# Residual rows added by the matrix engine behind the output projection, projections in halves, layer norm and router pieces placed anew

## What was changed

The residual rows are added in PSUM: `project_out` has one more matmul per tile, the identity against the rows of `x`, in the same accumulation. The layer norm then reads `Q_BANK` where it read `resid`, and the VectorE addition is gone. The query projection goes out in halves in units (0, 0) and (0, 1), the projection of values and that of keys apart in units (2, 0) and (2, 1), the output projection per tile in units (1, 2) and (1, 3). VectorE's normalisation, layer norm and router pieces stand in other units, and two products with the ranks become one instruction.

```diff
...
 FIN_STEPS = 18
 NO_ROW = 1 << 20
-LN_STEPS = 10
+LN_STEPS = 9
 GATE_STEPS = 24
 F_DEEP = 4
...
         LOGITS = KV_BANK[:, SEQ + P:SEQ + P + 2 * EXPERTS]
         RANKS = [KV_BANK[:, SEQ + P + EXPERTS * (2 + t):SEQ + P + EXPERTS * (3 + t)] for t in range(2)]
+        BOTH_RANKS = KV_BANK[:, SEQ + P + EXPERTS * 2:SEQ + P + EXPERTS * 4]
         SCORES = [S_BANK[0], S_BANK[1], S_BANK[2], S_BANK[1]]
         DOWN = [O_BANK, S_BANK[2]]
...
 
             def load_xn(b, par):
-                need(sp, ln_step, LN_STEPS * (b - 2) + 1)
+                need(sp, wo_done, b - 1)
                 sp.dma_start(xn[par], x[bass.ds(b * SEQ, SEQ), :].rearrange("(t p) d -> p t d", p=P)
                              ).then_inc(xn_loaded[par], 16)
...
         @block.tensor
         def _(pe):
-            def project_q(b, par, h):
+            def project_q(b, par, h, halves=(0, 1)):
                 pe.wait_ge(xt_loaded[par], 16 * (h + 1))
                 need(pe, q_hi_ready, b)
                 need(pe, q_lo_ready, b - 2)
                 need(pe, x1t_copied, b - 3)
-                for m in range(2):
+                for m in halves:
                     for c in range(KC):
                         last = pe.matmul(Q_BANK[:, SEQ * m:SEQ * m + SEQ], wq_sb[:, c, P * m:P * m + P],
                                          xt[par][:, c, :], start=(c == 0), stop=(c == KC - 1))
-                last.then_inc(q_projected, 1)
-
-            def project_kv(b, par, of_v, of_k):
+                if m == 1:
+                    last.then_inc(q_projected, 1)
+
+            def project_kv(b, par, of_v, of_k, ends):
 
                 need(pe, k_lo_ready, b + 1)
...
                             last = pe.matmul(KV_BANK[:, at:at + GROUPS * HD], xt[par][:, c, P * t:P * t + P],
                                              wv_sb[:, c, :], start=(c == 0), stop=(c == KC - 1))
-                    if not of_k:
-                        last.then_inc(kv_projected, 1)
                 if of_k:
                     for c in range(KC):
                         last = pe.matmul(KV_BANK[:, 0:SEQ], wk_sb[:, c, :], xt[1 - par][:, c, :],
                                          start=(c == 0), stop=(c == KC - 1))
+                if ends:
                     last.then_inc(kv_projected, 1)
 
...
                 last.then_inc(l_turned, 1)
 
-            def project_out(b, par):
+            def project_out(b, par, tiles):
                 pe.wait_ge(normed, 2 * b + 2)
                 if isinstance(b, int) and b == 0:
...
 
                 pe.wait_ge(q_lo_ready, min(b + 2, BATCH - 2))
+                pe.wait_ge(xn_loaded[par], 16 * (b // 2 + 1))
                 need(pe, x1t_copied, b)
-                for t in range(2):
+                for t in tiles:
+                    to = Q_BANK[:, DIM * t:DIM * t + DIM]
                     for c in range(KC):
-                        last = pe.matmul(Q_BANK[:, DIM * t:DIM * t + DIM], attn_T[par][:, c, P * t:P * t + P],
-                                         wo_sb[:, c, :], start=(c == 0), stop=(c == KC - 1))
-                last.then_inc(wo_done, 1)
+                        pe.matmul(to, attn_T[par][:, c, P * t:P * t + P], wo_sb[:, c, :], start=(c == 0), stop=False)
+                    last = pe.matmul(to, ident, xn[par][:, t, :], start=False, stop=True)
+                if t == 1:
+                    last.then_inc(wo_done, 1)
 
             def turn_x1(b, par):
...
                         if u < 3:
                             turn_probs(b, g, u)
-                        if (g, u) == (at_g, 1) and two_ahead:
-                            project_q(b + 2, par, h + 1)
-                        if (g, u) == (at_g + 1, 1) and ahead:
-                            project_kv(b + 1, o, True, two_ahead)
-                        if (g, u) == ((3, 0) if ahead else (2, 1)) and two_behind:
+                        if (g, u) in ((at_g, 0), (at_g, 1)) and two_ahead:
+                            project_q(b + 2, par, h + 1, (u,))
+                        if (g, u) == (2, 0) and ahead:
+                            project_kv(b + 1, o, True, False, not two_ahead)
+                        if (g, u) == (2, 1) and two_ahead:
+                            project_kv(b + 1, o, False, True, True)
+                        if g == 1 and u >= 2 and one_behind:
+                            project_out(b - 1, o, (u - 2,))
+                        if (g, u) == ((3, 1) if ahead else (2, 0)) and two_behind:
                             ranks(b - 2, par)
                         if g == 3 and u == 1 and one_behind:
...
                     if g == 0 and one_behind:
                         values(b - 1, o, 1)
-                    if g == 1 and one_behind:
-                        project_out(b - 1, o)
                     if g == 3 and one_behind:
                         gate(b - 1, o)
...
             pe.wait_ge(w_loaded, 16 * 3)
             pe.wait_ge(xt_loaded[0], 16)
-            project_kv(-1, 1, False, True)
+            project_kv(-1, 1, False, True, True)
             project_q(0, 0, 0)
             for u in range(4):
                 scores(0, 0, 0, 0, u)
             project_q(1, 1, 0)
-            project_kv(0, 0, True, True)
+            project_kv(0, 0, True, True, True)
             scores(0, 0, 0, 1, 0)
             attention_loop(pe, body)
...
             last_b = BATCH - 1
             values(last_b, 1, 1)
-            project_out(last_b, 1)
+            project_out(last_b, 1, (0, 1))
             shared_up(0, 0)
             shared_up(0, 1)
...
             def ln_first_root(b):
 
-                act.wait_ge(ln_step, LN_STEPS * b + 6)
+                act.wait_ge(ln_step, LN_STEPS * b + 5)
                 act.activation(small[:, 1, :], small[:, 0, :], ACT.Ln).then_inc(ln_root, 1)
                 act.wait_ge(ln_root, 2 * b + 1)
...
                         if (g, u) == (at_g, 2) and two_ahead:
                             split_q(b + 2)
-                        if (g, u) == (at_g + 1, 2):
+                        if (g, u) == (2, 2):
                             if ahead:
                                 copy_v(b + 1, o)
                             if two_ahead:
                                 split_k(b + 2)
-                        if g == 2 and u == 2 and one_behind:
+                        if (g, u) == (2, 1) and one_behind:
                             ln_first_root(b - 1)
                         if g == 3 and u == 1 and one_behind:
...
                 dve.tensor_tensor(attn_T[par][:, pp, :], O_BANK[:, 0:SEQ], l_rows[:], ALU.mult).then_inc(normed, 1)
 
-            def ln_stats(b, par, h):
-                n = LN_STEPS * b
+            def ln_stats(b):
                 dve.wait_ge(wo_done, b + 1)
-                dve.wait_ge(xn_loaded[par], 16 * (h + 1))
-                need(dve, x1_ready, 2 * b)
-                dve.tensor_tensor(resid[:].rearrange("p t d -> p (t d)"), Q_BANK[:],
-                                  xn[par].rearrange("p t d -> p (t d)"), ALU.add).then_inc(ln_step, 1)
-                dve.wait_ge(ln_step, n + 1)
                 for t in range(2):
-                    dve.bn_stats(bn[:, t, :], resid[:, t, :]).then_inc(ln_step, 1)
+                    dve.bn_stats(bn[:, t, :], Q_BANK[:, DIM * t:DIM * t + DIM]).then_inc(ln_step, 1)
 
             def ln_moments(b):
                 n = LN_STEPS * b
-                need_apart(dve, ln_step, n + 3, passed)
+                need_apart(dve, ln_step, n + 2, passed)
                 for t in range(2):
                     dve.bn_aggr(mv[:, t, :], bn[:, t, :]).then_inc(ln_step, 1)
-                dve.wait_ge(ln_step, n + 5)
+                dve.wait_ge(ln_step, n + 4)
                 dve.tensor_scalar(small[:, 0, :], mv[:, :, 1], EPS, None, ALU.add).then_inc(ln_step, 1)
 
...
             def ln_apply(b, par, h):
                 dve.wait_ge(ln_root, 2 * b + 2)
-                polish(ln_step, LN_STEPS * b + 6, small, 2)
+                polish(ln_step, LN_STEPS * b + 5, small, 2)
                 need(dve, x1t_ready, b - 1)
                 need(dve, scattered[par], 16 * 2 * TOPK * (h - 1))
                 need(dve, x1_kept[par], 32 * h)
                 for t in range(2):
-                    dve.tensor_scalar(x1[b % ROW_BUFS][:, t, :], resid[:, t, :], mv[:, t, 0:1], small[:, 6, t:t + 1],
+                    dve.tensor_scalar(x1[b % ROW_BUFS][:, t, :], Q_BANK[:, DIM * t:DIM * t + DIM], mv[:, t, 0:1], small[:, 6, t:t + 1],
                                       ALU.subtract, ALU.mult).then_inc(x1_ready, 1)
 
...
                 elif piece == 10:
                     dve.wait_ge(ranks_ready, b + 1)
-                    for t in range(2):
-                        ins = dve.tensor_tensor(
-                            picked[:, t], onehot[:, t],
-                            RANKS[t].unsqueeze(1)
-                            .to_broadcast([P, TOPK, EXPERTS]), ALU.mult)
-                        ins.then_inc(picks, 1)
```

(29 more changed lines are left out.)

## The program it belongs to

```python
q = (x @ Wq.T).reshape(B, S, G, rep, D); k = (x @ Wk.T).reshape(B, S, G, D); v = (x @ Wv.T).reshape(B, S, G, D)
attn = softmax(einsum('bqgrd,bkgd->bgrqk', q, k) * scale + alibi_bias)
x = layernorm(x + einsum('bgrqk,bkgd->bqgrd', attn, v).reshape(B, S, Hd) @ Wo.T)
scores = sigmoid(xf @ gate_w.T)          # 8 groups of 4 experts: the best 4 groups, then the best 6 experts
w = 2.5 * top_w / sum(top_w)
y = einsum('tei,te,edi->td', silu(xf @ w11) * (xf @ w33), c, w22)   # c holds w at the chosen experts
shared = (silu(xf @ sw1.T) * (xf @ sw3.T)) @ sw2.T
x = layernorm(x + y + shared)
```

## Where the time went without the edit

| what | value |
|---|---|
| median of 3 runs | 513.25 us |
| the profiled execution's own time | 511.54 us |
| its span | 509.7 us |
| TensorE busy | 459.6 us (90%) |
| VectorE busy | 366.1 us (72%) |
| ScalarE busy | 319.3 us (63%) |
| GpSimd busy | 235.9 us (46%) |
| attention loop | to about 203 us |
| expert slots | about 252 to 470 us |

### Its profile

How to read it: one execution, slowest core, us unless ns; L and a number is a source line. 1 busy time by engine, 2 the same in 40 slices (tenths; PEclk the granted TensorE clock), 3 DMA queues, 4 the chain that set the end, 5 groups by cost and what they waited for, 6 DMA issues and landing times.

```text
span 509.7 us, 13082 instructions
## 1 busy us (share of the span) xinstructions
PE 459.6 (90%) x3250; PEld 380.7 (75%) x3251; DVE 366.1 (72%) x1710; ACT 319.3 (63%) x1087; POOL 235.9 (46%) x254
## 2 busy tenths in 40 slices
PE   5999988979798987989699999999999999999983
PEld 3666776758576665544499989999999999998762
DVE  4446679897999989884457767777777777760774
ACT  2889899999999998241055555555555555561034
POOL 5200000737273554777526576666666666572000
PEclk9999989998998989999989999999999999999997
DMA  6516373959698669999479655555555555424994
GB/s 211 199 56 156 103 168 117 248 149 281 164 272 180 204 186 274 335 418 416 146 214 292 197 165 153 160 165 152 161 161 157 167 163 169 119 47 179 420 414 142
DMA packets 61036, 102.94 MB, mean 202 GB/s; under 512 B 9013, under 2 KB 44858, under 8 KB 59840
## 3 DMA queue, kind: packets, MB, share of 16 engines
q1 hardware_dynamic: 45792, 69.64, 45.4%
q0 software_dynamic: 10752, 26.13, 15.6%
q10 hardware_dynamic: 4448, 6.65, 4.3%
HBM read 60.62 MB, written 41.76 MB: 201 GB/s over the span
## 4 chain that ended last, share of the span: by engine, by line
PE 52%; DVE 15%; ACT 9%; issue 8%; DMA 7%; POOL 7%; SPq 1%; POOLq 0%; DVEq 0%; ACTq 0%
PE bank L742 22%; PE bank L751 13%; POOL routed L1474 7%; ACT probs L848 6%; DVE s_neg L1041 6%; DMA expert_w<-expert_out 5%; PE bank L546 4%; PE bank L510 3%; PE bank L732 3%; PE bank L560 2%; ACT pT L859 1%; PE bank L805 1%; PE bank L529 1%; PE bank L577 1%; DMA wq_sb<-wq 1%
## 5 line engine op out<-in xcount | busy, mean ns | idle before, releaser
L1490 POOL DMA_INDIRECT expert_out<-rows,out_row x128 | 131.0, 1024 | 81.8 <-issue 59.8
L1474 POOL DMA_INDIRECT routed<-rows,position x96 | 93.8, 978 | 133.3 <-DVE position L1207 104.9
L848 ACT ACTIVATE probs<-s_neg,m_neg 128x128 f32<-128x128 f32 (+1 forms) x256 | 114.1, 452 | 10.2 <-DVE m_neg L1041 9.0
L1041 DVE CUSTOM_DVE_ANT_0 s_neg<-bank,bias_sb 128x128 f32<-128x128 f32 (+1 forms) x256 | 79.3, 349 | 26.4 <-PE bank L546 22.9
L751 PE MATMUL bank<-expert_w,ea 128*128 x256 | 85.9, 417 | 4.3 <-DVE ea L1368 2.2
L957 ACT ACTIVATE eg<-bank 128x128 f32<-128x128 f32 x128 | 35.5, 278 | 82.1 <-PE bank L742 82.1
L742 PEld LDWEIGHTS bank<-x1T,xn_both 128*128 128x128 f32 x512 | 68.0, 195 | 3.6 <-issue 0.2
L742 PE MATMUL bank<-x1T,xn_both 128*128 128x128 f32 x512 | 68.9, 278 | 0.0
L964 ACT ACTIVATE rows<-bank,pick 128x256 f32<-128x256 f32 x128 | 60.1, 469 | 3.5 <-DVE out_row L1381 3.0
L859 ACT ACTIVATE pT<-bank 128x512 f32<-128x512 f32 x96 | 56.2, 587 | 4.8 <-PE bank L560 3.5
L947 ACT ACTIVATE x1T<-bank 128x256 f32<-128x256 f32 x128 | 49.3, 385 | 9.6 <-PE bank L732 9.4
(11 more groups left out here) (180 smaller groups left out, 803.0 us busy)
## 6 DMA issues: line engine op xcount, KB each, us to landing
xg_all<-routed SPq DMA_DIRECT2D x128, 137.5 KB, 2.2
expert_w<-expert_out SPq DMA_DIRECT2D x16, 768.0 KB, 13.4
expert_w<-expert_weights SPq DMA_DIRECT2D x9, 1024.0 KB, 21.1
q_pack<-q_scratch SPq DMA_DIRECT2D x24, 256.0 KB
routed<-empty SPq DMA_DIRECT2D x8, 550.0 KB
k_pack<-k_scratch SPq DMA_DIRECT2D x12, 256.0 KB
expert_w<-expert_weights ACTq DMA_DIRECT2D x8, 384.0 KB
xt<-xT SPq DMA_DIRECT2D x8, 256.0 KB, 2.8
```

The lines of the kernel that those rows point to most:

```text
L848: act.activation(probs[g % 2][qb][:, 2 * pair + r, :], s_neg[u][:, r, 0:n], ACT.Exp, bias=m_neg[:, u, r:r + 1], scale=-1.0, accum_out=row_ ...
L1041: dve.tensor_tensor_reduce(out=s_neg[u][:, r, 0:n], in0=SCORES[u][:, n * r:n * r + n], in1=bias_sb[:, REP * g + 2 * pair + r, SEQ - n:SEQ] ...
L1474: pool.indirect_dma_start(routed, bass.IndirectOffsetOnAxis(ap=position[b % ROW_BUFS][:, t, j:j + 1], axis=0), rows[b % ROW_BUFS][:, t, :] ...
L1490: pool.indirect_dma_start(expert_out, bass.IndirectOffsetOnAxis(ap=out_row[:, k:k + 1], axis=0), ey[k], None, bounds_check=TOKENS * TOPK - ...
```

## Forecast, written ahead of the run

The prediction took the loop to be bounded by nearly full ScalarE and VectorE, ScalarE idle only 2.7 us of 50. It summed 4 us there and 1.5 to 2 us behind to about 6 us: 507.3 us, range 502.5 to 511.5.

## On the chip

Run time went down by 1.6%.

The kernel after takes 505.24 us, the median of 4 runs (504.19 to 506.04), against 513.42 us of the kernel before (the median of the three runs above and a fourth, 513.6 us). The ratio is 0.9838, with a 95% interval of 0.9813 to 0.9862: 8.2 us, or 1.6%, faster. The profiled execution took 504.57 us (511.54 before), its span 502.7 us (509.7 before).

The account below looks back on a forecast made before the run.

Parts of the forecast that it names:

- The addition leaves VectorE: Attention loop: the residual add leaves VectorE, 0.68 us per batch, seven of eight inside the loop; ceiling about 4.8 us.
- TensorE pays for it out of idle time: Attention loop: two more matmuls for the add cost TensorE about 0.9 us per batch; it has idle time there.
- The query projection in halves removes a wait of 0.72 us six times: Attention loop: halves remove VectorE's wait for scores queued behind the query projection, 0.72 us six times; ceiling about 4.3 us.
- The loop yields 4 us: Attention loop: of a ceiling of about 9 us only 4 us count, ScalarE being idle only 2.7 us of 50.
- The tail yields 1.5 to 2 us: Behind the loop: batch 5's positions and the stores move up some 3.5 us; shared expert work leaves hardly 1.5 to 2.
- The way to slower: Loop: VectorE waits for turned sums, TensorE's added matmuls hold back scores; 1 us per body, about 515 us; chance 0.06.

## Review

### Why the prediction was right, and where it was not

The change makes the kernel 1.6% faster (505.24 for 513.42 us), for two causes in the attention loop, worth 3.2 and 4.1 us in the traces. The loop is 6.7 us shorter up to the layer norm of batch 6 (195.15 for 201.87 us). Six bodies (the stretch from one batch's layer norm to the next) took 141.0 us and take 133.7: 3.2 us of the difference are two falls of TensorE's clock, 4.1 us shorter bodies beside that; 0.6 us go off because the first of the six starts later (61.48 for 60.88 us). The profiled executions differ by 7.0 us, the medians by 8.2, since the profiled one of before was 1.9 us below its median and that of after 0.7.

**Cause one, 3.2 us: TensorE's clock no longer falls in the loop.** Before, the granted clock fell to its lower level four times, each time in or within 1.1 us behind a wait of TensorE of 0.7 or 0.8 us around a body's end. Two of these falls made a body 24.6 us instead of 23.0 long; the other two cost nothing. With six unread matmuls per body put into those waits and the order of all other work left alone, the old kernel kept its clock, the bodies of that kind all took 23.0 us, and the time was 508.45 us instead of 512.67 (ratio 0.9928, interval 0.9905 to 0.9950). The Trainium skill, page "TensorE: Matmul & The Clock Gate", section "A second HAM failure mode: psum-queue depth-cycling", tells of a kernel whose TensorE "micro-idles between MM groups" often enough that its clock goes to and fro; the trace agrees in so far as no wait of TensorE between the start of such a body and the fall was over 0.77 us. What in the new order keeps the clock up is not shown.

**Cause two, 4.1 us: two about equally long stretches in a body were shortened together.** Two chains run side by side through a body up to the layer norm: VectorE's own work with the residual addition, and TensorE's row of query, value, key and output projections. With the value and key projections put behind the output projection and the addition off VectorE, a body takes 22.4 to 22.5 us. With the addition back on VectorE it took 23.0 us (507.54 us in all), with value and key projections back ahead of the output projection 23.1 us (508.28 us), with both query and key-value projections back 23.1 us and falls of the clock (511.52 us). The residual move alone in the old order gained nothing (513.95 us; 22.9 us for a body without a fall): the chain went over to TensorE, which had got the work. So in bodies 2 to 5, which give 2.2 of the 4.1 us, each of the two moves was needed. The last two bodies give the other 1.9 us (22.33 to 21.44 and 23.39 to 22.39 us) and have fewer projections. There the early values and keys cost 0.3 us in body 6 and nothing in body 7, the addition 0.4 us in body 6 and 1.0 us in body 7, where the clock fell besides; for body 7 the addition and VectorE's new order are not told apart. That the two moves suffice is not shown either: VectorE's new order of units and the output projection per tile stayed in all runs from the new kernel. With the residual on TensorE and the projections early, these other moves shortened no body (23.1 us with them, 22.9 without). The two stretches are still about equal: of two bodies of the new kernel, 22.41 and 22.50 us long, the first has VectorE alone on its chain for its last 8 us, the second TensorE from 119.9 to 127.3 us, nearly to its end at 128.8.

Point by point against what was forecast, 507.3 us with a range of 502.5 to 511.5:

- *The addition leaves VectorE, 0.68 us per batch, part of which shows.* Right as a term: 0.5 to 0.6 us per body in the new order. It was wrong to say that TensorE pays for it out of idle time: in the old order it does not, and there the term is worth nothing.
- *The query projection in halves removes a wait of 0.72 us six times.* This step failed for the length of a body. With the queries whole again and the rest as after, the profiled bodies are 22.4 to 22.5 us, no longer than with halves, though VectorE waits 0.3 to 0.4 us for scores again. The time lay in the value and key projections standing ahead of the output projection, which the forecast did not speak of. Over its six runs that kernel took 508.18 us, with a lower mean clock in five of them than in any run of the new kernel; whether the halves are worth something through the clock is open.
- *The loop yields 4 us, since ScalarE is nearly full.* Too low: 6.7 us. ScalarE's idle time bounded the body well (21.8 of 22.5 us is now busy), but 3.2 us came from bodies that a low clock had stretched. The granted clock of 0.93 stood in the very row that was quoted, and was passed over.
- *The tail yields 1.5 to 2 us, since the routing positions of batch 5 come two units earlier.* This failed too. They come 10 us earlier (3.3 of it beyond the loop's gain, for 3.5 forecast), but GpSimd, which scatters the rows by them, then waits 3.76 us for those of batch 6, which come only 5.0 us earlier (213.06 for 218.10). The ranks that these are made from stand on TensorE behind the last output projection, now 2.7 us long with the residual (1.8 before), and 6.9 us of the shared expert's matmuls. The expert stage opens 6.05 us earlier, 0.7 less than the loop gained.
- *The way to slower: VectorE waits for the turned sums in the normalisation set one unit earlier.* Of small weight: from 84 to 195 us the waits over 0.2 us of this kind sum to 0.4 us.

So the sum came near, 6 us for 8.2, and partly by luck: one term was too low (the loop), one too high (the tail), and the clock, 3.2 us, was left out. Of the 7.0 us between the profiled executions the loop is 6.7, the tail takes 0.7 back, and 0.9 lie in the expert slots, where no cause is known.

### What to carry to other kernels

Where two engines' chains meet at one instruction and are equally long, an edit of either alone can measure zero (513.95 us here, for 512.67); look at which engine the chain of waits goes over to, and shorten both. Read the granted clock body by body ahead of any sum: equal bodies of unequal length with a low clock in the longer ones name a gain that needs no less work, though not every fall has a price. A few unread matmuls in TensorE's short waits are a cheap test for it.

### What was not expected of the hardware

- Added TensorE work made the kernel faster: 1.3 us more per body (21.3 busy us for 20.0), 508.45 us for 512.67.
- A fall of the clock has no fixed price. In the kernel before it cost 1.6 us in a body with a query projection behind it and nothing in the last two bodies, which have none (22.33 and 23.39 us with a fall, 22.31 and 23.36 without). With the residual move alone it cost 0.7 to 0.9 us (23.78 and 23.64 us, for 22.91 and 22.94 without), and in the new kernel with queries, keys and values early again 0.5 us even in the last body (22.86 us, for 22.35 without).
- Reading the bank made the layer norm's last step slower, 539 for 408 ns a piece, while its statistics took the same (419 for 418 ns).
- Not settled: why the clock before fell at bodies 2 and 4 and not at 3 and 5, which have the same waits of 0.7 and 0.8 us; and which part of the new order keeps the clock up. It held in the profiled loop with the query projection alone or the value and key projections alone put back, and fell with both put back; with the residual back on VectorE it held up to the last body and fell there.
